# Attention's value product turned round: values stationary in 32-column tiles, exponentials moving

### What is the reference?

```python
xn = layernorm(x)                              # 4 x 512 x 512
q, k, v = rope(xn @ wq), rope(xn @ wk), xn @ wv  # 16 heads of 32; 8 key/value heads
p = softmax(q @ k.T / sqrt(32))   # the reference's mask comes out as zero everywhere:
                                  # all 4 key blocks are selected, and it takes the larger mask
a = (p @ v) @ wo
h = silu(xn @ Wu.T) * (xn @ Wg.T)              # weights rounded to -1, 0, 1 times a scale, 2048 wide
out = x + a + h @ Wd.T
```

### What was edited?

The values (high or low part, 128 keys x 32) and a block of ones are now stationary, and the float16 exponentials (128 keys x 512 queries) move. Four heads are worked on together: a slot is one tile of 128 keys of a group of four heads, and each head's product goes to its own 32 partitions of two PSUM banks, one for the product and one for the sums. Five passes of four matmuls make a slot's share. After four slots VectorE takes the reciprocal of the whole sum bank and multiplies, ScalarE makes the high part and GpSimd the low part, already with channels on the partitions; the transposes and their copies go. Loops over heads and batches are written out.

```diff
-        v_all = sb("v_all", [P, T, KV, 2 * HD + 1], F16)
+        v_all = sb("v_all", [P, T, KV, 2 * HD], F16)
+        ones = sb("ones", [P, HD], F16)
...
-        def attn_pool(pool, n, j, h):
-
-            pool.wait_ge(ef_done, n + 1)
-            ge(pool, attn_done, 2 * n)
-            nc.gpsimd.tensor_tensor(norm_a[:], norm_e[:, j], norm_f[:, j], ALU.add)
...
-            nc.gpsimd.tensor_tensor(hi, norm_e[:, j], norm_f[:, j], ALU.add).then_inc(attn_done, 1)
-            pool.wait_ge(attn_done, 2 * n + 1)
-            nc.gpsimd.tensor_tensor(lo, norm_a[:], hi, ALU.subtract).then_inc(attn_done, 1)
+        def attn_lo(pool, b, g):
+
+            pool.wait_ge(ahi_done, b * GROUPS + g + 1)
+            nc.gpsimd.tensor_tensor(a_t[:, 1, g, :], attn[:], a_t[:, 0, g, :], ALU.subtract).then_inc(alo_done, 1)
...
+        def attn_hi(act, b, g):
+
+            act.wait_ge(attn_done, b * GROUPS + g + 1)
+            if g == 0:
+                ge(act, wo_ready, b * T)
+            nc.scalar.copy(a_t[:, 0, g, :], attn[:]).then_inc(ahi_done, 1)
...
+            if h % T == 1 and h > T:
+                attn_hi(act, b, h // T - 1)
...
-        def attn_t_dve(dve, b, t):
-
-            dve.wait_ge(aT_ready, (b - 1) * T + t + 1)
-            if t == 0:
-                dve.wait_ge(hid_done, b * 2 * H)
-            nc.vector.tensor_copy(a_t[:, :, :, t * P:(t + 1) * P].rearrange("p s c n -> p (s c) n"),
-                                  bank16(t).rearrange("p (k n) -> p k n", n=P)).then_inc(attnT_ready, 1)
...
-        def normalise(dve, n, j):
-
-            dve.wait_ge(pv_done, n + 1)
-            o = psum[:, 6 + j, 0:T * (2 * HD + 1)].rearrange("p (t d) -> p t d", t=T)
-            ge(dve, ef_done, n)
-            nc.vector.reciprocal(rden[:], o[:, :, 2 * HD:2 * HD + 1]).then_inc(rden_done, 1)
+        def normalise(dve, b, g):
+
+            n = b * GROUPS + g
+            dve.wait_ge(pv_done, (n + 1) * T)
+            nc.vector.reciprocal(rden[:], psum[:, DEN, :]).then_inc(rden_done, 1)
             dve.wait_ge(rden_done, n + 1)
-            ge(dve, attn_done, 2 * (n - 1))
-            r = rden[:].to_broadcast([P, T, HD])
-            nc.vector.tensor_tensor(norm_e[:, j], o[:, :, 0:HD], r, ALU.mult).then_inc(e_done, 1)
-            dve.wait_ge(e_done, n + 1)
-            nc.vector.tensor_tensor(norm_f[:, j], o[:, :, HD:2 * HD], r, ALU.mult).then_inc(ef_done, 1)
+            ge(dve, alo_done, n)
+            nc.vector.tensor_tensor(attn[:], psum[:, OUT, :], rden[:], ALU.mult).then_inc(attn_done, 1)
...
-            if not is_(h, 0):
-                normalise(dve, n - 1, 1 - j)
...
+            if h % T == 0 and h > 0:
+                normalise(dve, b, h // T - 1)
...
-        def attn_t_pe(pe, b, t):
...
-        def pe_pv(pe, n, j, g):
-
+        def pe_pv(pe, b, h):
+
+            n, buf, kt = b * H + h, h % 2, h % T
             pe.wait_ge(pl_ready, 2 * n + 2)
-            ge(pe, ef_done, n - 1)
-            for t in range(T):
-                at, mid, end = (t * (2 * HD + 1) + k for k in (0, HD, 2 * HD + 1))
-                q_ = slice(t * P, (t + 1) * P)
-                for kt in range(T):
-                    nc.tensor.matmul(psum[:, 6 + j, at:end], ph[:, j, kt, q_], v_all[:, kt, g, :],
-                                     start=kt == 0, stop=False)
-                for kt in range(T):
-                    m = nc.tensor.matmul(psum[:, 6 + j, mid:end], pl[:, j, kt, q_], v_all[:, kt, g, HD:],
-                                         start=False, stop=kt == T - 1)
-            m.then_inc(pv_done, 1)
+            if kt == 0:
+                ge(pe, attn_done, n // T)
+
+            def passes(bank, weights, src, start, stop):
+                for j in range(T):
+                    m = nc.tensor.matmul(psum[j * HD:(j + 1) * HD, bank, :], weights(h // T * 2 + j // 2),
+                                         src[:, buf, j, :], start=start, stop=stop)
+                return m
+
+            v_hi = lambda g: v_all[:, kt, g, HD:2 * HD]
+            v_lo = lambda g: v_all[:, kt, g, 0:HD]
+            one_ = lambda g: ones[:]
+            passes(OUT, v_hi, ph, kt == 0, False)
+            passes(OUT, v_lo, ph, False, False)
+            passes(DEN, one_, ph, kt == 0, False)
+            passes(OUT, v_hi, pl, False, kt == T - 1)
+            passes(DEN, one_, pl, False, kt == T - 1).then_inc(pv_done, 1)
...
-            for kt in (2 * half, 2 * half + 1):
-                m = nc.tensor.matmul(psum[:, kt, :], stk[0:ROWS, H + g, kt * P:(kt + 1) * P],
-                                     stk[0:ROWS, h, :], start=True, stop=True)
+            for j in (2 * half, 2 * half + 1):
+                head = h // T * T + j
+                m = nc.tensor.matmul(psum[:, j, :], stk[0:ROWS, H + head // 2, kt * P:(kt + 1) * P],
+                                     stk[0:ROWS, head, :], start=True, stop=True)
```

More of the change, by code:

```diff
@@ L89, in build @@
         t_down = as16(late[:, 0:4096]).rearrange("p (e d) -> p e d", e=ET)
-        a_tok = as16(late[:, 4096:6144]).rearrange("p (s t d) -> p s t d", s=2, t=T)
+        a_t = as16(late[:, 4096:6144]).rearrange("p (s c n) -> p s c n", s=2, c=C)
         y = late[:, 6144:8192].rearrange("p (t d) -> p t d", t=T)
@@ L123, in build @@
         h32 = act_raw[:, 3:5, :]
-        a_t = act_raw[:, 0:4, :].rearrange("p a b -> p (a b)").bitcast(F16).rearrange(
-            "p (s c n) -> p s c n", s=2, c=C)
         wo_raw = act_raw[:, 0:4, :]
[L128 to L131, removed]
+        rden = sb("rden", [P, S], F32)
+        attn = sb("attn", [P, S], F32)
         mx = sb("mx", [P, T, H], F32)
@@ L156, in build @@
         BU, BG = 4, 5
+        OUT, DEN = 6, 7
+        GROUPS = H // T
         DOWN_BANK, WO_BANK = (4, 7, 6, 7), (6, 7, 6, 7)
@@ L185, in build @@
             up_ready gate_ready tanh_done t1_done h32_ready hid_done
-            rden_done e_done ef_done attn_done
-            aT_ready attnT_ready down_ready wo_ready y1_done y_ready""".split()
+            rden_done attn_done ahi_done alo_done
+            down_ready wo_ready y1_done y_ready""".split()
         s = {n: sem(n) for n in names}
@@ L198, in build @@
          up_ready, gate_ready, tanh_done, t1_done, h32_ready, hid_done,
-         rden_done, e_done, ef_done, attn_done,
-         aT_ready, attnT_ready, down_ready, wo_ready, y1_done, y_ready) = (s[n] for n in names)
+         rden_done, attn_done, ahi_done, alo_done,
+         down_ready, wo_ready, y1_done, y_ready) = (s[n] for n in names)
         up_in, gate_in, down_in = ([sem(f"{w}_in{c}") for c in range(C)] for w in ("up", "gate", "down"))
@@ L215, in down_piece @@
             at = E + (i - 1) * PIECE
-            return hid_raw[:, bass.ds(at, PIECE)], flat[2][:, bass.ds(at, PIECE)]
+            return hid_raw[:, at:at + PIECE], flat[2][:, at:at + PIECE]
         BELOW_BY_DVE = ((0, 0), (0, 1))
@@ L224, in build @@
         block = ctx.enter_context(nc.Block())
[L226 to L244, removed]
         def ge(eng, s, value):
-            if not isinstance(value, int) or value > 0:
+            if value > 0:
                 eng.wait_ge(s, value)
@@ L279, in _ @@
             rows_of_maxima(0)
-            with sp.Fori(1, B) as b:
+            for b in range(1, B):
                 ge(sp, y_out, (b - 1) * T * 16)
@@ L328, in hidden_pool, with slot_pool @@
                                     ALU.subtract).then_inc(hid_done, 1)
-        def attn_pool(pool, n, j, h):
-            pool.wait_ge(ef_done, n + 1)
-            ge(pool, attn_done, 2 * n)
-            nc.gpsimd.tensor_tensor(norm_a[:], norm_e[:, j], norm_f[:, j], ALU.add)
-            hi = a_tok[:, 0, :, bass.ts(h, HD)]
-            lo = a_tok[:, 1, :, bass.ts(h, HD)]
-            nc.gpsimd.tensor_tensor(hi, norm_e[:, j], norm_f[:, j], ALU.add).then_inc(attn_done, 1)
-            pool.wait_ge(attn_done, 2 * n + 1)
-            nc.gpsimd.tensor_tensor(lo, norm_a[:], hi, ALU.subtract).then_inc(attn_done, 1)
[L341 to L346, removed]
-            if not is_(h, 0):
-                attn_pool(nc.gpsimd, n - 1, 1 - j, h - 1)
-        def last_head_pool(pool, b):
-            attn_pool(pool, b * H + H - 1, 1, H - 1)
+        def attn_lo(pool, b, g):
+            pool.wait_ge(ahi_done, b * GROUPS + g + 1)
+            nc.gpsimd.tensor_tensor(a_t[:, 1, g, :], attn[:], a_t[:, 0, g, :], ALU.subtract).then_inc(alo_done, 1)
+        def slot_pool(b, h):
+            pool, n = nc.gpsimd, b * H + h
+            if h == 0:
+                hidden_pool(pool, n, 0, 0)
+            if h < H - 1:
+                hidden_pool(pool, n + 1, (h + 1) % 2, h + 1)
+            if h % T == 1 and h > T:
+                attn_lo(pool, b, h // T - 1)
         @block.gpsimd
@@ L356, in _ @@
             nc.gpsimd.memset(minus_half[:], -0.5).then_inc(setup, 1)
-            nc.gpsimd.memset(v_all[:, :, :, 2 * HD:2 * HD + 1], 1.0).then_inc(setup, 1)
+            nc.gpsimd.memset(ones[:], 1.0).then_inc(setup, 1)
             pool.wait_ge(setup, 3)
```

(156 more changed lines are left out.)

### Where does the old version spend its time?

How to read it: one execution, slowest core, us unless ns; L and a number is a source line. 1 busy time by engine, 2 the same in 40 slices (tenths; PEclk the granted TensorE clock), 3 DMA queues, 4 the chain that set the end, 5 groups by cost and what they waited for, 6 DMA issues and landing times.

```text
span 873.3 us, 15760 instructions
## 1 busy us (share of the span) xinstructions
PE 715.7 (82%) x5328; PEld 356.8 (41%) x5328; DVE 649.0 (74%) x931; ACT 456.0 (52%) x529; POOL 455.4 (52%) x396
## 2 busy tenths in 40 slices
PE   0443535689996999999968999999959999999698
PEld 0221211135443544445534544455525444555353
DVE  4559746969995579789972699788935797899622
ACT  2535437168883432298962421698925322989500
POOL 1236331889997311189993210499962111899900
PEclk9975657589998999999989999999979999999899
DMA  9700400010000100110001000200001001100001
GB/s 338 293 1 0 174 18 0 3 48 2 1 0 1 49 1 1 51 50 1 0 2 51 1 1 0 99 2 0 1 3 49 1 1 50 50 1 0 1 2 48
DMA packets 13947, 30.46 MB, mean 35 GB/s; under 512 B 1984, under 2 KB 3136, under 8 KB 12864
## 3 DMA queue, kind: packets, MB, share of 16 engines
q1 hardware_dynamic: 13888, 29.66, 9.2%
HBM read 25.33 MB, written 4.19 MB: 34 GB/s over the span
## 4 chain that ended last, share of the span: by engine, by line
issue 34%; POOL 27%; PE 24%; DVE 11%; POOLq 2%; ACT 1%; DMA 1%; DVEq 0%; SPq 0%; ACTq 0%
POOL hid_raw L324 10%; PE psum L1102 9%; PE psum L958 7%; POOL norm_a L334 5%; POOL late L337 4%; POOL hid_raw L327 4%; DVE mx L682 3%; PE psum L974 2%; PE psum L1004 2%; DVE p L634 1%; DVE t_up L842 1%; POOL t_gate L380 1%; PE psum L1120 1%; DVE t_up L836 1%; PE psum L1086 1%
## 5 line engine op out<-in xcount | busy, mean ns | idle before, releaser
L756 DVE TENSOR_TENSOR pl<-p,ph 128x1024 f16<-128x1024 f32 x128 | 186.3, 1456 | 16.3 <-ACT ph L528 14.8
L682 DVE TENSOR_REDUCE mx<-psum 128x2 f32<-128x1024 f32 x128 | 151.3, 1217 | 26.7 <-PE psum L1004 25.0
L525 ACT ACTIVATE p<-psum,coef 128x1024 f32<-128x1024 f32 x128 | 142.5, 1113 | 27.5 <-PE psum L1156 22.9
L1102 PE MATMUL psum<-late,hid_raw 128*128 128x512 f16 x512 | 127.8, 400 | 33.8 <-POOL hid_raw L327 27.9
L528 ACT ACTIVATE ph<-psum,coef 128x1024 f16<-128x1024 f32 x128 | 142.6, 1114 | 0.0
L324 POOL TENSOR_TENSOR hid_raw<-act_raw,one 128x512 f32 (+1 forms) x64 | 90.9, 1420 | 79.8 <-DVE act_raw L746 79.8
L1171 PE MATMUL psum<-xn_t,t_up 128*128 128x512 f16 x512 | 124.1, 386 | 7.1 <-DVE act_raw L741 7.1
L1171 PE MATMUL psum<-xn_t,t_gate 128*128 128x512 f16 x512 | 123.2, 384 | 0.0
L1004 PE MATMUL psum<-stk_raw 96*128 96x512 f16 x256 | 86.5, 424 | 40.9 <-DVE mx L682 39.2
L327 POOL TENSOR_TENSOR hid_raw<-act_raw,hid_raw 128x512 f32 (+1 forms) x64 | 112.5, 1758 | 10.0 <-POOL hid_raw L324 8.7
L958 PE MATMUL psum<-w_qkv,xn_t 128*128 128x512 f16 x384 | 100.4, 405 | 2.2 <-ACT xn_t L454 2.2
(11 more groups left out here) (110 smaller groups left out, 928.2 us busy)
## 6 DMA issues: line engine op xcount, KB each, us to landing
x_in<-x SPq DMA_DIRECT2D x5, 1024.0 KB, 5.4
hid_raw<-w_up_t SPq DMA_DIRECT2D x4, 1024.0 KB, 10.5
late<-w_gate_t SPq DMA_DIRECT2D x4, 1024.0 KB, 18.2
hid_raw<-w_down_t SPq DMA_DIRECT2D x4, 1024.0 KB, 9.0
late<-x SPq DMA_DIRECT2D x4, 1024.0 KB, 5.4
out<-late SPq DMA_DIRECT2D x16, 256.0 KB, 2.2
stk_raw<-wq SPq DMA_DIRECT2D x1, 1024.0 KB, 9.8
act_raw<-wo SPq DMA_DIRECT2D x1, 1024.0 KB, 23.2
```

What stands on the lines that cost most here:

```text
L525: nc.scalar.activation(p32[:, half, :], scores, ACT.Exp, scale=SC)
L682: nc.vector.tensor_reduce(mx[:, t, h:h + 2], psum[:, 2 * (g % 2):2 * (g % 2) + 2, :], AX.X, ALU.max).then_inc(mx_done, 1)
L756: nc.vector.tensor_tensor(pl[:, j, 2 * half:2 * half + 2, :].rearrange("p a b -> p (a b)"), p32[:, half, :], ph[:, j, 2 * half:2 * half + ...
L1102: m = nc.tensor.matmul(psum[:, DOWN_BANK[t], :], hid[:, e, s_, t * P:(t + 1) * P], t_down[:, e, :], start=k == 0, stop=k == 2 * ET - 1)
```

### How fast was the old version?

| | before |
|---|---|
| measured, median of 3 | 879.23 us (876.18 to 879.33) |
| span of the profiled execution | 873.3 us |
| TensorE matmuls busy | 715.7 us (82%) |
| VectorE busy | 649.0 us (74%) |
| ScalarE busy | 456.0 us (52%) |
| GpSimd busy | 455.4 us (52%) |

### Faster or slower?

About level: a run takes 0.35% more time than it did.

The changed kernel takes 880.09 us (median of 20 runs, 877.22 to 883.91) against 877.25 us for the kernel before (20 runs, 874.56 to 879.6). The ratio is 1.0035, 95% interval 1.002 to 1.005: slower by about a third of a per cent, where 907 us had been predicted.

The account below looks back on a forecast made before the run. It took TensorE to set the pace in the head slots. Sum: 879 us, +30 for the longer value product, +8 for stalls, -10 for transposes, end and first batch, giving 907 us, range 880 to 965.

Parts of the forecast that it names:

- Slots limited by TensorE, the product longer by 0.4 to 0.7 us: Head slots: TensorE sets the pace; value product takes 1.3 to 1.6 us instead of 0.88, over 64 slots, about +30 us.
- Stalls at the end of a group, 8 us: Every fourth slot: reciprocal and product come together and the bank can't be refilled until they end; estimated +8 us.
- the lump on VectorE: Every fourth slot: the 512-wide reciprocal and the product come at once; four reciprocal elements had cost 0.173 us.
- These engines had no gap to close, since TensorE was full: GpSimd and VectorE, per head: three operations each become three larger steps per four heads; no gain counted in the slots.
- its ways to the other side: Tiles overlap perfectly (+13 us), lumps hide, freed engines shorten first batch's slots and boundaries by over 20 us: about 868 us; faster 0.13.
- The transposes, -10 us: 32 transposes, about 1.8 us per batch, and mostly hidden copies of 2.5 us go; with end and first batch, about -10 us.

### Why was the prediction wrong?

**The outcome in one line.** The change has three effects of 11 to 32 us, and they cancel. In medians: before 877.9 us; with the loops alone written out 859.1 us; turned round as well, but with a copy in the reciprocal's place, 848.5 us; with the reciprocal 880.1 us (measured beside 877.3 us for the kernel before). That is -18.8, -10.6 and +31.6 us. The main cause of "no change" is that the reciprocal over a whole bank, 3.35 us every four slots instead of 0.17 us per head, takes back all that the written-out loops (18.8 us) and the rest of the turn (10.6 us) gain. The two steps of the prediction that failed most are that it left the written-out loops out of its sum and that it held GpSimd to have no gap to close.

**Slots limited by TensorE, the product longer by 0.4 to 0.7 us: right, at its lower end.** Twenty matmuls of 0.216 us, four tiles side by side, took the product from 0.88 to 1.29 us. A slot grew from 5.20 to 5.62 us. From slot 0's scores to slot 15's in a later batch this is 5.3 us (77.0 with written-out loops against 82.3 us with the copy), and only 0.9 us in the first batch (83.1 to 83.9), whose slots were already longer. So +17 us in all, not the +30 us of the sum: the term was taken times 64 slots, and against the old kernel about 40 pay it (17 / 0.41). Leaving one pass of the five out saved 13.3 us and took ordinary slots from 5.62 to 5.40 us, which shows that the length is on the path.

**Stalls at the end of a group, 8 us: the mechanism was right and the size four times too small.** The prediction named the lump on VectorE and the bank that can't be refilled, but gave it a round figure because only a four-element reciprocal was in the trace (0.173 us). At 512 elements it takes 3.348 us, and a copy of that shape 0.684 us. Replacing it by the copy gave back 31.6 us: three waits of about 1.6 us inside the slots of each later batch (15 us in all), 6 us in the first batch's slots, and the rest behind the slots, where the last reciprocal of each batch delays GpSimd's last parts and the quotient, and where the granted clock sank to 0.50 behind the longer wait (16 down matmuls in 5.30 instead of 3.61 us). The Trainium skill, in "VectorE: DVE Perf Modes", section "First, the fixed hardware budget", says that the reciprocal runs as an iterative division with a repeat count of 8. The trace agrees in direction: the reciprocal costs 4.9 times the copy (3348 / 684), not eight times.

**"These engines had no gap to close, since TensorE was full": wrong.** TensorE was full inside the slots, but GpSimd ran behind it, and the down projection waits for GpSimd's last hidden parts. In the kernel before, 10.3 us passed between the last slot's scores and the first down matmul, and the list of waits had it: 27.9 us of TensorE waiting for GpSimd, 4 times. With two of GpSimd's three steps per head left out the old kernel took 848.1 us, 29.8 us less, with the later batches' slots unchanged. The change takes 94 us of work off GpSimd and shortens that stretch to 5.2 us: about 16 us gained over the kernel with written-out loops. The wait costs twice: behind it the granted clock was at 0.50, and the first 16 down matmuls took 5.0 to 6.2 us in the old kernel's four batches, where they take 3.61 us at 2.4 GHz. The prediction read the busy slots and not the wait at their end. It did name the gain among its ways to the other side (freed GpSimd and VectorE shorten the batch boundaries, and with them the first batch's slots, by over 20 us) but gave that a small chance; between the old kernel with written-out loops and the turned one with the copy, the wait for GpSimd gave back 19 us and the batch boundaries 9 us, while the lumps did not hide.

**"The loops are written out": not in the sum at all.** This is the step that failed most plainly: the sum put the loops at nothing and gave no reason. Written out alone, they are worth 18.8 us. The trace of before showed part of it, 2.95 us of "issue" on TensorE at each of two turns, 5.9 us in its list of waits. Behind the first of the two pauses the granted clock also fell to 0.50 (24 matmuls in 7.03 us instead of 5.34). Of the 16.7 us by which the two traces differ, about 8 us lie at the batch turns, 4 us in the slots and 5 us in the wait for GpSimd. Every engine turns its own loops, and how the gain divides among them was not isolated.

**The transposes, -10 us: almost nothing on the path.** A front runs from the first down matmul to the next batch's first scores. With the copy, and so without transposes, the three fronts take 91.2 us against 92.6 to 93.9 us with the loops written out and nothing turned, and the end of the kernel 42.7 against 45.7 us, about 9 us together. But in the fronts the whole difference lies in the first 16 down matmuls, far from the transposes: they take 3.61 us with the copy and 5.82, 4.97 and 6.21 us without the turn, behind waits for GpSimd of 0.95 to 1.8 us and 5.5 to 5.6 us. So this is the clock behind GpSimd's wait (granted 0.50 without the turn, 1.00 with the copy), 6.2 us in the fronts and 1.6 us more at the end. Where the 1.8 us of transposes stood in a front, TensorE now waits 1.19 us for a copy on ScalarE, and about 0.4 us is left of them. With the reciprocal the fronts take 92.1 to 95.0 us and the end 44.9 us: the quotient's wait and the sunk clock take that back. The transposes were not taken out by themselves.

**The sum again, with measured terms:** loops -19, longer product +17, shorter wait for GpSimd -19, batch boundaries -9 (mostly the clock behind that wait), wide reciprocal +32: together +2, measured +2.8. The terms are differences between kernels that follow one another, so that the agreement is no test of them. What turning round alone did, against written-out loops, is 880.1 - 859.1 = +21 us. The forecast of +28 us is near this by luck: its product was too dear (+30 for +17), its stalls too cheap (+8 for +32) and its gains too small (-10 for -28), and the loops had been passed over.

### What carries over to other kernels?

Go through a diff's side parts, a loop written out above all, and price each from the trace: pauses called "issue" at a loop's turn, and the slow matmuls behind them, are real terms. An engine that is full in the slots is not alone in setting the end: look at who is waited for when the slots are over, and at the matmuls behind that wait, which here ran at half the clock. And a step that has only been seen on four elements has no price at 512; when it gathers into a lump in front of a bank that has no second copy, the kernel can lose most of its added time: here 31.6 us for 16 x (3.348 - 0.684) = 42.6 us.

### What did the runs show of the hardware?

- Four 128x32 column tiles ran side by side without a visible loss between passes: 0.217 us from pass to pass (600.42, 600.63, 600.85), the time of one 512-column matmul, with weights loaded for each. Twenty matmuls took 1.29 us with the way in and out, against an estimate of 20 x 0.216 = 4.32 us one after another.
- About 0.1 us was lost on either side of the tiled stretch: the gate product ends by its pace at 598.15 + 1.73 = 599.88 and the first pass starts at 599.98; the last ends at 601.07 and the scores start at 601.17. In the kernel before, where nothing is tiled, there is no such gap (603.24 + 1.73 = 604.97, and the product starts at 604.96). The Trainium skill, in "TensorEngine Tiling (Array Packing)", section "Key Properties", says that changing the tiling mode drains TensorE; the trace agrees with that, with these 0.1 us. It does not set the drain apart from the weight load, which on either side starts only with its first matmul (at 599.97 and 601.17).
- A loop's turn stopped TensorE for 2.95 us, twice. Behind the first pause the granted clock sank to 0.50 for some 2 us; behind the second it stayed at 1.00.
- Behind the wait for GpSimd of 6.9 us the granted clock was at 0.50, and 16 matmuls of 512 columns took 5.01 us; behind a wait of 0.96 us it stayed at 1.00, and they took 3.61 us.
